# A chain of four attention blocks on one core: both rounds in one unrolled order, x loaded first, score maxima as threads

## What was changed

Four threads take the place of two: each stream has a main thread and one of maxima (steps A, m, M, F). Each engine gets an order of its own; letters a and b are the main and maxima thread of stream 0, c and d those of stream 1, and a number says how many steps of that thread follow. The hardware loop and its semaphore counts are gone; both rounds stand one after the other in each thread. x of both streams is loaded first, x of the next round as soon as its buffer is free. `w_qkv` is loaded at once, the kept weights and tables (`hone`, `jsel`, `hsum`) after the first layer norm of the second attention; a place of weights is refilled when both streams have read it. The mask tables shared by the batch are made at the first `v0`. Core of the diff:

```diff
-STEPS = [*PROJECT[0], *MAXIMA[0], *PROBS[0], *FINISH[0],
...
+MAIN = [*PROJECT[0], *PROBS[0], *FINISH[0],
...
+MAXIMA = [step for a in range(4) for step in maxima_steps(a)]
+THREADS = [(s, kind) for s in range(STREAMS) for kind in ("main", "maxima")]
+ROUNDS = B // STREAMS
+TURNS = {
+    "PE": (
+        "c1 a4 c1 a3 c5 a1 c2 a1 b17 d1 b1 a1 d2 a1 d1 a1 d1 a3 d2 a1 d1 a1 d4 a2 d1 a1 d2 a2 d2 a5 d1 a1 c1 a3 c4  "
...
+    "DVE": (
+        "c1 a4 c1 a3 c7 a2 b17 d1 b1 a1 d1 a1 d1 a2 d1 a1 d1 a2 b1 d6 a1 d1 a2 d1 a1 d1 a4 d2 a1 d1 a2 d1 a3 d1 c1  "
...
+def schedule(turns):
+    lists = {"main": MAIN, "maxima": MAXIMA}
+    steps = [[(s, it, name) for it in range(ROUNDS) for name in lists[kind]] for s, kind in THREADS]
...
+ORDER = {e: schedule(TURNS[e]) for e in ENGINES}
...
         @block.sync
+            load_x(0, batches[0])
             sp.dma_start(ident[:, :], arg["ident"]).then_inc(w_first.sem, 16)
+            load_x(0, batches[1])
             sp.dma_start(pvec[:, :], arg["pvec"]).then_inc(w_first.sem, 16)
...
+                if it + 1 < ROUNDS:
+                    yield "r12"
+                    sp.wait_ge(lin_dve.sem, LIN_OUT[z.s, it, "wo"])
+                    load_x(it + 1, z)
                 yield "r15"
...
-            with sp.Fori(0, B // STREAMS) as it:
-                sp.wait_ge(dve_iter.sem, dve_iter.at(it, 1))
-                in_order(batch, it)
+            in_order("SP", batch, maxima)
...
         @block.gpsimd
-            pool.wait_ge(w_first.sem, 2 * 16)
-            load(0, 0)
...
+            load_first("w_qkv")
+            pool.wait_ge(batches[1].x_in.sem, 16)
+            for n in PLACES[0][0][1:]:
+                load_first(n)
...
+            def replace(it, place, use, last_read):
+                pool.wait_ge(lin_full.sem, max(LIN_N[s, it, last_read] for s in range(STREAMS)) + 1)
+                load(place, use)
...
         @block.tensor
+                        n = A_TILE[z.s, it, a, p, i]
+                        if n >= 2:
+                            pe.wait_ge(sA_max.sem, A_DONE[A_AT[n - 2]] + 1)
...
-            with pe.Fori(0, B // STREAMS) as it:
-                pe.wait_ge(dve_iter.sem, dve_iter.at(it, 1))
-                pe.wait_ge(act_iter.sem, act_iter.at(it, 1))
-                in_order(batch, it)
+            in_order("PE", batch, maxima)
...
         @block.vector
-            with dve.Fori(0, B // STREAMS) as it:
-                links[0] = 0
-                in_order(batch, it)
-                for z in batches:
-                    dve.wait_ge(z.out_st.sem, z.out_st.at(it, 1))
...
+            in_order("DVE", batch, maxima)
```

More of the change, by code:

```diff
@@ L40 @@
 STREAMS = 2
-TILES = [h * 2 * k // 512 for _, h, _, _, k, _ in ATT]
+PARTS = (1, 1, 1, 1)
+HEADS = [att[1] // n for att, n in zip(ATT, PARTS)]
+TILES = [h * 2 * att[4] // 512 for att, h in zip(ATT, HEADS)]
 LAG = [1 if m == "mul" else 0 for *_, m in ATT]
[L45 to L51, removed]
 FOLD = (2, 3)
@@ L79, with maxima_steps @@
     + ["r12", "r13", "r14", "r15"]
-STEPS = [*PROJECT[0], *MAXIMA[0], *PROBS[0], *FINISH[0],
[L81 to L87, removed]
[10 rows of a table removed]
[L100 to L111, removed]
+MAIN = [*PROJECT[0], *PROBS[0], *FINISH[0],
+        *PROJECT[1], *PROBS[1], *FINISH[1], *HIDDEN[1],
+        *PROJECT[2], *PROBS[2], *FINISH[2], *HIDDEN[2],
+        *PROJECT[3], *PROBS[3], *FINISH[3], *SHIFT]
+AHEAD = 2
+def maxima_steps(a):
+    steps = []
+    for p in range(PARTS[a]):
+        tiles = [f"A{a}.{p}.{i}" for i in range(TILES[a])]
+        if p:
+            tiles[AHEAD:AHEAD] = [f"M{a}.{p - 1}", f"F{a}.{p - 1}"]
+        steps += tiles + [f"m{a}.{p}"]
+    return steps + [f"M{a}.{PARTS[a] - 1}", f"F{a}.{PARTS[a] - 1}"]
+MAXIMA = [step for a in range(4) for step in maxima_steps(a)]
+THREADS = [(s, kind) for s in range(STREAMS) for kind in ("main", "maxima")]
+ROUNDS = B // STREAMS
+ENGINES = ("PE", "ACT", "DVE", "POOL", "SP")
+TURNS = {
[17 rows of a table added]
+    "ACT": (
[12 rows of a table added]
+    "DVE": (
[12 rows of a table added]
+    "POOL": (
[20 rows of a table added]
+}
+def schedule(turns):
+    lists = {"main": MAIN, "maxima": MAXIMA}
+    steps = [[(s, it, name) for it in range(ROUNDS) for name in lists[kind]] for s, kind in THREADS]
+    order, at = [], [0] * len(THREADS)
+    for turn in turns.split():
+        t, n = "abcd".index(turn[0]), int(turn[1:])
+        order += steps[t][at[t]:at[t] + n]
+        at[t] += n
+    assert at == [len(x) for x in steps]
     return order
-ORDER = schedule()
+ORDER = {e: schedule(TURNS[e]) for e in ENGINES}
 PV = (("ln1_s", 2), ("ln1_b", 2), ("sbq", 2), ("sbk", 2), ("ln2_s", 2), ("ln2_b", 2), ("cbq", 2),
@@ L157, with lin_tiles @@
 }
[L158 to L161, removed]
+LIN_STEPS.update({f"M{a}.{p}": f"{att[0]}_m{p} d" for a, att in enumerate(ATT) for p in range(PARTS[a])})
+def lin_tiles(engine):
+    return [(s, it, n, by) for s, it, step in ORDER[engine]
+            for n, by in zip(*[iter(LIN_STEPS.get(step, "").split())] * 2)]
@@ new lines, with numbered, position @@
+LIN = lin_tiles("PE")
+LIN_N = {tile[:3]: i for i, tile in enumerate(LIN)}
+LIN_BY = {n: by for *_, n, by in LIN}
+LIN_OUT = {tile[:3]: i + 1 for e, by in (("ACT", "a"), ("DVE", "d"))
+           for i, tile in enumerate(t for t in lin_tiles(e) if t[3] == by)}
+def numbered(engine, events):
+    return {e: i for i, e in enumerate((s, it) + e for s, it, step in ORDER[engine] for e in events(step))}
+def position(step, kind):
+    return tuple(int(x) for x in step[1:].split(".")) if step[0] == kind and step.count(".") == (kind != "e") + 1 else None
@@ new lines, in max_tile, with raw_tile, raw_mul, exp_tile @@
+def max_tile(step):
+    at = position(step, "A")
+    return [at] if at else []
+def raw_tile(step):
+    at = position(step, "B")
+    return [at] if at and at[2] < TILES[at[0]] else []
+def raw_mul(step):
+    return [at for at in raw_tile(step) if LAG[at[0]]]
+def exp_tile(step):
+    at = position(step, "B")
+    return [at[:2] + (at[2] - LAG[at[0]],)] if at and at[2] >= LAG[at[0]] else []
+def new_run(step):
+    return [at[:2] + (at[2] // 4,) for at in exp_tile(step) if at[2] % 4 == 0]
+def pv_product(step):
+    if position(step, "e"):
+        return [position(step, "e") + (TILES[position(step, "e")[0]] // 4 - 1,)]
+    return [at[:2] + (at[2] // 4 - 1,) for at in exp_tile(step) if at[2] % 4 == 1 and at[2] >= 4]
@@ new lines, in runs_per_group, with new_group, copied_group @@
+def runs_per_group(a):
+    return ATT[a][4] // P // 2
+def new_group(step):
+    return [at[:2] + (at[2] // runs_per_group(at[0]),) for at in pv_product(step) if at[2] % runs_per_group(at[0]) == 0]
+def copied_group(step):
+    if position(step, "e"):
+        return [position(step, "e") + (HEADS[position(step, "e")[0]] // 4 - 1,)]
+    return [at[:2] + (at[2] // (4 * runs_per_group(at[0])) - 1,) for at in exp_tile(step)
+            if at[2] % (4 * runs_per_group(at[0])) == 3 and at[2] >= 4 * runs_per_group(at[0])]
@@ L214, in __init__ @@
             self.rmax, self.nmax = own("rmax", 64), own("nmax", 64)
-            self.mtok, self.mT = own("mtok", 256, BF), own("mT", 256, BF)
+            self.mtok = own("mtok", 256, BF)
+            self.mT = [own(f"mT{p}_", 256, BF) for p in range(max(PARTS))]
             self.stat, self.mv, self.veps, self.rstd = own("stat", 12), own("mv", 4), own("veps", 2), own("rstd", 2)
@@ L299, in value_columns, with in_order, rounds @@
             return self.vau[:, o:o + 32]
[L301 to L308, removed]
+    def in_order(engine, main, maxima=None):
+        def rounds(program, z):
+            for it in range(ROUNDS):
+                for name in program(it, z):
+                    yield it, name
+        programs = {"main": main, "maxima": maxima}
+        steps = {(s, kind): rounds(programs[kind], batches[s]) for s, kind in THREADS if programs[kind]}
+        at = {thread: next(x) for thread, x in steps.items()}
+        for s, it, name in ORDER[engine]:
+            thread = (s, "maxima" if name[0] in "AmMF" else "main")
+            if at.get(thread) == (it, name):
+                at[thread] = next(steps[thread], None)
+        assert not any(at.values()), at
     with ctx:
@@ L376, in build @@
         set_dve = Signal("set_dve", 1)
+        sm_ok = Signal("sm_ok", 1)
         set_pool = Signal("set_pool", 1)
[L378 to L392, removed]
+        lin_full, lin_act, lin_dve = Signal("lin_full", 0), Signal("lin_act", 0), Signal("lin_dve", 0)
+        sA_full, sA_max = Signal("sA_full", 0), Signal("sA_max", 0)
+        sB_raw, sB_msk, sB_full = Signal("sB_raw", 0), Signal("sB_msk", 0), Signal("sB_full", 0)
+        p_full, pv_run, o_out = Signal("p_full", 0), Signal("pv_run", 0), Signal("o_out", 0)
+        dve_link, act_link = Signal("dve_link", 0), Signal("act_link", 0)
         block = ctx.enter_context(nc.Block())
@@ L453, in bounce, with maxima @@
                     at += n * hd
```

(213 more changed lines are left out.)

335 lines of the change are left out of this document (117 added, 218 removed), and 76 rows, old and new, of tables (LIN_STEPS, TURNS).

## The computation

```python
def attention(q, k, v, mask):                        # sa and ca
    scores = jnp.einsum('bhqd,bhkd->bhqk', q, k) / jnp.sqrt(jnp.float32(HD))
    scores = scores * mask - 10000.0 * (1.0 - mask)
    probs = jax.nn.softmax(scores, axis=-1)
    return jnp.einsum('bhqk,bhkd->bhqd', probs, v)
...
def step(s, rkvw):                                   # recurrence of the last block
    r_t, k_t, v_t, w_t = rkvw
    a = k_t[..., :, None] * v_t[..., None, :]
    out = jnp.einsum('bhi,bhij->bhj', r_t, u * a + s)
    s = a + w_t[..., :, None] * s
    return (s, out)
...
x = _L0_xattn_ref(x, ctx_2048, mask_1x1xSxS2_fc1, ...)
x = _L1_xattn_ref(ctx_2048, x, mask_BxS2_ik0, ...)
x = _L2_xattn_ref(x, ctx_2048, mask_Bx1xSxS2_ff0, ...)
x = _L3_xattn_ref(x, ctx_2048, ...)
```

## The kernel as it stood

| | before |
|---|---|
| median of 3 | 1314.37 us (1307.45 to 1315.19) |
| profiled execution, its own time | 1311.8 us |
| its span | 1310.0 us |
| PE busy | 982.9 us (75%) |
| DVE busy | 858.1 us (66%) |
| ACT busy | 438.6 us (33%) |
| POOL busy | 92.2 us (7%) |
| mean granted TensorE clock | 0.853 of full speed |

### Profiler output for the unedited kernel

One profiled execution on the slowest core, in us unless ns is written; L12 is line 12 of the kernel. 1 busy time (PEld: TensorE's weight loads), 2 busy tenths in 40 slices (PEclk: granted clock), 3 DMA queues, 4 the chain that ended last, 5 costly groups with the idle time before them and its releaser, 6 DMA issues.

```text
span 1310.0 us, 18631 instructions
## 1 busy us (share of the span) xinstructions
PE 982.9 (75%) x5552; PEld 602.0 (46%) x5552; DVE 858.1 (66%) x2452; ACT 438.6 (33%) x826; POOL 92.2 (7%) x117
## 2 busy tenths in 40 slices
PE   2596787878897687886655877788788886888866
PEld 2244444652466233665542444456325552336644
DVE  4878877357514867687649787763774257677884
ACT  1033136311661286310220332263126522852102
POOL 3001100110001100000010011001100020000000
PEclk9698898985998689997875988989769985869978
DMA  7604130383012400000045053104800223000000
GB/s 251 142 1 135 47 65 1 95 203 50 18 34 68 117 1 2 2 1 0 4 115 109 2 137 81 29 1 133 198 17 18 51 95 73 3 1 2 1 0 17
DMA packets 45764, 75.95 MB, mean 58 GB/s; under 512 B 5872, under 2 KB 36720, under 8 KB 43032
## 3 DMA queue, kind: packets, MB, share of 16 engines
q1 hardware_dynamic: 38624, 48.86, 17.2%
q0 software_dynamic: 6464, 23.73, 5.4%
q10 hardware_dynamic: 576, 2.13, 0.4%
HBM read 60.25 MB, written 14.25 MB: 57 GB/s over the span
## 4 chain that ended last, share of the span: by engine, by line
PE 41%; DVE 27%; issue 14%; DMA 10%; ACT 6%; SPq 1%; DVEq 1%; POOL 1%; ACTq 0%; POOLq 0%
PE psL L604 7%; PE psO L720 6%; PE psA L658 6%; DVE psA L1265 4%; PE psB L686 4%; PE psL L767 3%; DVE rmax L1265 3%; PE psL L611 3%; DVE stk L1471 3%; PE psB L700 3%; DVE psB L1299 3%; DMA stk<-scr_k0la 2%; PE psL L632 2%; PE psL L883 2%; DMA res<-in_x 2%
## 5 line engine op out<-in xcount | busy, mean ns | idle before, releaser
L1265 DVE CUSTOM_DVE_ANT_0 psA<-psA,pm 128x256 f32<-128x256 f32 (+1 forms) x512 | 239.3, 516 | 89.3 <-PE psA L658 82.4
L989 ACT ACTIVATE pt<-psB 128x512 f32<-128x512 f32 x320 | 186.8, 599 | 300.0 <-PE psB L704 203.8
L658 PE MATMUL psA<-stk 96*128 96x256 bf16 (+1 forms) x640 | 183.8, 373 | 107.0 <-DVE rmax L1265 71.0
L686 PE MATMUL psB<-stk 98*128 98x256 bf16 (+1 forms) x768 | 153.6, 302 | 23.4 <-DVE psB L1312 9.9
L658 PEld LDWEIGHTS psA<-stk 96*128 96x128 bf16 x640 | 56.9, 108 | 214.0 <-DVE rmax L1265 168.4
L604 PE MATMUL psL<-actT,place 128*128 128x256 f32 x448 | 127.1, 440 | 18.8 <-ACT actT L955 7.9
L720 PE MATMUL psO<-pt,pm 128*32 128x256 f32 x1536 | 116.6, 426 | 12.2 <-ACT oh L1007 8.0
L604 PEld LDWEIGHTS psL<-actT,place 128*128 128x128 f32 x448 | 97.0, 224 | 43.1 <-issue 18.4
L686 PEld LDWEIGHTS psB<-stk 98*128 98x128 bf16 (+1 forms) x768 | 69.1, 105 | 94.7 <-DVE psB L1312 23.0
L522 POOL TENSOR_TENSOR rstd<-veps,mhalf 128x2 f32<-128x2 f32 x28 | 19.7, 702 | 1022.5 <-DVE veps L1206 808.9
L1265 DVE DVE_READ_ACCUMULATOR2_ANT rmax<- 128x1 f32 x640 | 90.4, 141 | 0.0
(11 more groups left out here) (183 smaller groups left out, 1419.0 us busy)
## 6 DMA issues: line engine op xcount, KB each, us to landing
scr_q<-stk SPq DMA_DIRECT2D x16, 384.0 KB, 3.2
stk<-scr_q SPq DMA_DIRECT2D x16, 384.0 KB
stk<-scr_q SPq DMA_DIRECT2D x16, 256.0 KB
place<-in_W_w POOLq DMA_DIRECT2D x4, 1024.0 KB, 6.6
place<-in_W_m POOLq DMA_DIRECT2D x4, 1024.0 KB, 6.6
place<-in_W_w_qkv POOLq DMA_DIRECT2D x3, 768.0 KB, 4.6
stk<-scr_q SPq DMA_DIRECT2D x16, 128.0 KB
place<-in_W_w_kv POOLq DMA_DIRECT2D x3, 512.0 KB, 5.8
```

The costliest lines, as they stand in the source:

```text
L658: mm = pe.matmul(psA[n % 2][:, j * keys:j * keys + keys], qs[0:rows, h0 + j, qc * P:qc * P + P], ks[0:rows, (h0 + j) // per, :], start=Tru ...
L686: mm = pe.matmul(t[:, j * S:j * S + S], ks[0:full_rows, hh // per, c * P:c * P + P], qs[0:full_rows, hh, :], start=(j == 0 and mode != "ad ...
L989: act.activation(pt_tile(r, i % 4), psB[n % 3][:, :], ACT.Exp, bias=bias).then_inc(p_full.sem, 1)
L1265: ins = dve.tensor_tensor_reduce(t, t, madd, 1.0, NEG, ALU.add, ALU.max, z.rmax[:, qc * 32 + h0 + j:qc * 32 + h0 + j + 1])
```

## Expected

The prediction took TensorE to set the rate in the middle of the kernel. From 1314 us it took off 33 (turn between rounds), 9 (first loads) and 45 (new orders), giving 1227 us, range 1165 to 1280.

## Measured

Run time went up by 1.2%.

| | before | after |
|---|---|---|
| median | 1313.15 us of 4 (1307.45 to 1315.19) | 1327.72 us of 4 (1322.22 to 1333.37) |
| ratio after to before | | 1.012, 95% interval 1.009 to 1.015 |
| profiled execution, its own time | 1311.8 us | 1331.91 us |
| its span | 1310.0 us | 1330.1 us |
| PE busy | 982.9 us | 987.3 us |

The kernel became 1.2% slower; I had forecast 6.6% faster. The work is the same (5552 matmul records and 2452 of VectorE in both), so what changed is when it is done. The turn between the rounds comes 30 us later than before, at 687.84 us instead of 657.88 (the last operation of round one), so the stretch of after that answers to 600 to 700 us in the earlier trace rows is 630 to 730 us. The row has busy us of PE, PEld, DVE, ACT and POOL, then the granted clock, the DMA share and GB/s.

A forecast was written before the change was run, and what follows sets the result against it.

The forecast's parts named there:

- 45 us from the new orders: Before score tiles: maxima threads and per-engine orders give back 45 us, under half of TensorE's 107.0 us idle.
- My rival: Fixed per-engine orders leave TensorE at unready steps; wait before score tiles doubles, about 1380 us; chance of slower 0.09.
- 33 us from the turn between the rounds: Between rounds: without the barrier one stream starts round two during the other's tail, saving about 33 us.
- 9 us from the first loads: At the start: loading x and w_qkv first gives back 6 to 12 us, counted as 9.
- Nothing for straight-line code: Whole program: code is streamed either way, unrolling only adds unrepeated instructions; priced at nothing.

## Afterwards

### Why the prediction was wrong

The change makes one straight-line program of two rounds, starts the loads otherwise, gives the score maxima a thread and each engine an order of its own. I forecast 1227 us from 1314, in a range of 1165 to 1280; it took 1327.72 us, against 1313.15 before. **The main cause is the new orders of the three computing engines: with the old shared order put back on all five engines and all else of the change kept, the kernel took 1299.5 us, 28.2 us less, and with it put back on TensorE, VectorE and ScalarE alone 1296.95 us.** The rest of the change is a gain: 6.3 us for the missing barrier and about 7 us for the loads and straight-line code together.

- **The failing step: 45 us from the new orders.** I took less than half of the 107.0 us that TensorE idles before score tiles, 71.0 of it released by VectorE's maxima, as what a separate thread would give back. The group moved to 104.2 us, with 80.6 released by VectorE, and the orders cost 28.2 us. With the old order under the otherwise changed kernel the same group is 113.3 us, and the kernel is the faster one: the row did not even move the same way as the time. It says what a better order could give at that place, not what this one does. A look at the lists in the diff would have warned: TensorE's new list still has a stream's maxima (as `b17`, sixteen tiles and the step behind them) after its projections and ahead of its probabilities. Only in three of the sixteen attentions does a first score tile stand ahead of one projection of its own stream, that of the values.
- **Where the orders lose.** The second stream's layer norm behind the second attention of round one comes at 264.48 us, with the old order at 243.36. With the old order up to that point only, the kernel took 1311.27 us, 16.4 of the 28.2 back. From 60 us to that layer norm, for nearly the same matmuls, TensorE was busy 161.27 us instead of 144.24 at a granted clock of 0.80 instead of 0.90, and idle for 43.21 instead of 39.12. With round two moved wholly behind round one, which leaves the lists of this stretch as they are, it was busy 150.85 us at 0.86 and idle for 46.12. So the same lists cost 21.12 us there in one execution and 13.61 us in another, 17.03 and 6.61 us of it by the lower clock. The Trainium skill, "TensorE: Matmul & The Clock Gate", Part 1, says that the default state of the array's clock is throttled and that activity releases it; the trace agrees where TensorE has little to do, at 0.50 from 48 to 60 us of the changed kernel, in which it is busy for 6.17 us. The rows do not say what made the clock differ between the orders: TensorE is busy 79% of the time in both the stretch at 0.80 and the one at 0.90.
- **Where I named the mechanism.** My rival had TensorE stand at a step that is not ready while another is. Something of it is there: where two projections follow each other, VectorE goes 7.30 us from one masked tile of the other stream to the next, in the old order 4.14 us. The Trainium skill, "TensorE: Matmul & The Clock Gate", Part 1, under "Architectural detail", says that VectorE and ScalarE are strict FIFO; the trace agrees, since the scores of that masked tile ended at 120.30 us, and VectorE took it at 121.52, behind an instruction of its list that it began at 120.91. But I put it down to orders that differ by engine, and that is not borne out. With all engines made to follow TensorE's new sequence the kernel took 1384.51 us, and reached that layer norm at 265.42 us, as late as the changed one, with TensorE idle for 50.01 us of the stretch. Following one list changed VectorE's and ScalarE's order too, so this does not clear the differences between the engines either. And I gave this side 9 in 100.
- **33 us from the turn between the rounds.** It was 6.3 us: with the barrier put back under the old order the kernel took 1305.8 us. I read 55.08 us of TensorE work in 100 us as room that overlap would fill, with the last stream running out its recurrence alone. It is not alone: the two streams end a round 4.9 us apart (before, and in the old order) or 10.58 us apart (new), and without the barrier each goes from its last operation almost straight into its next layer norm. Without the barrier the 100 us that lie in the same way about the turn still hold only 58.80 us of TensorE work (old order) or 61.74 us (new). I take the low density to be each stream's own chain (recurrence, then the trip of the parts through memory), run by both at about the same time; no run tried to part it. The barrier's own was the wait for x, 8.29 us of VectorE's idle time.
- **9 us from the first loads.** The second stream's x is used at 12.76 us instead of 25.30, but the first maximum comes at 50.36 us, before at 49.71. The first projections wait for weights until 22.63 us (before, 20.30), a wait that I had taken from rows that show only x. The first score tile is then computed at 46.04 us, 2.2 us earlier than before, but VectorE still has row sums and splits to do and comes to its maximum only at 50.36. With the old order the four executions profiled reached that layer norm at 243.36 to 245.44 us, before at 245.19: the start and all else brought 2 us at most by then.
- **Nothing for straight-line code.** It is not the cause of the loss. The instructions fall from 18631 to 15620, the bytes of the two instruction queues from 1.23 to 0.99 MB, and the share of "issue" in the chain from 14% to 6%. Together with the loads it is worth 6.7 us (with the old order and a barrier, 1305.8 for 1312.53 us); how much is its own was not tried.

Three things stay open: which of the three engines' new lists costs the time, as the old one was not put back for any of them alone; whether the lower clock follows from them or adds something of its own; and where the other 11.8 of the 28.2 us go, behind the second attention of round one.

### What to carry to other kernels

Before counting on a barrier's removal, look at how far apart the streams end: with 5 to 10 us between them, the gain here was about the wait that the barrier held. Idle time in a row of the profile is no gain in itself; a new static order has to be read, step for step, for what it lets start earlier, and for long pieces put side by side while the other stream's engine waits. Change the order apart from the loads and the loop: here 13 us of gain were hidden under 28 us of loss, and the version with the old order is the better kernel (1299.5 us, 1.0% below before).

### What the runs showed of the hardware

TensorE's clock was about half of what the new orders cost. Over the whole span the changed kernel's TensorE was busy 987.3 us at 0.847, with the old order 970.5 us at 0.865, for the same 5552 records; that is 16.8 of the 31.3 us between those two spans, and the other 14.5 us are idle time.

The clock also differs between executions of one program. Up to the second attention of round one the same lists ran at 0.80 in one execution and at 0.86 in another, with 161.27 and 150.85 us of matmuls. Of nine executions of the kernel before, one took 1306.48 us at a mean clock of 0.865 and another 1315.06 us at 0.847. So a part of an order's cost that is read from one trace needs a second trace beside it.
